# Moving one weight's magnitude sum from VectorE to ScalarE in an eight-core gated block

## What was changed

ScalarE computes the absolute value of the down weights into a tile that is not yet in use, with a running sum along each partition into `w_abs[:, 2:3]`. This stands ahead of its ternary copy of the gate weights. VectorE's reduction over the same weights is taken out. TensorE's matmul of the magnitudes and VectorE's rounding of the down weights wait for the new semaphore.

```diff
@@ tensor
             pe.wait_ge(w_qk_ready, 2)
             turn_wq(1, ring[1][:])
-            pe.wait_ge(abs_summed, 3)
+            pe.wait_ge(down_abs_ready, 1)
             pe.wait_ge(ternT_ready, 2)
             mm(ring[0][:, 0:1], ones[:], w_abs[:, 2:3], start=True, stop=True).then_inc(abs_mm, 1)
             keep_warm(6, spare_fold)
@@ scalar
             values(1)
+            act.wait_ge(down_w_in, 16)
+            nc.scalar.activation(silu[:, 0, :], ffn_in[:, 2, :], ACT.Abs,
+                                 accum_out=w_abs[:, 2:3]).then_inc(down_abs_ready, 1)
             ternary(0, ring[0][:, 0:512])
@@ vector
                                     apply_absolute_value=True).then_inc(amax_ready, 1)
-            dve.wait_ge(down_w_in, 16)
-            magnitudes(2)
             dve.wait_ge(floor_ready, 1)
             dve.wait_ge(amax_ready, 1)
             stt(unit[:, 0, :], amax[:], 1.0 / QMAX, floor[:, 0, :], ALU.mult, ALU.max).then_inc(unit_ready, 1)
@@ vector
             nc.vector.reciprocal(adeq_inv[:], adeq[:, 1, :]).then_inc(adeq_inv_ready, 1)
+            dve.wait_ge(down_abs_ready, 1)
             round_weights(2)
             down_scale()
```

More of the change, by code:

```diff
@@ L221, in flamingo_core @@
         wq_landed = [sem("wq_low_landed"), sem("wq_high_landed")]
-        pick_parts, norm_ready = map(sem, ("pick_parts", "norm_ready"))
+        pick_parts, norm_ready, down_abs_ready = map(sem, ("pick_parts", "norm_ready", "down_abs_ready"))
         pool_const, dve_const, pick_const, gates_mm, gates_ready, w_turned, w_inT_ready, w_qk_mm = map(sem, (
```

## What the kernel has to compute

```python
def _weight_quant(w):
    scale = 1.0 / jnp.clip(jnp.mean(jnp.abs(w)), 1e-05)
    wq = jnp.clip(jnp.round(w * scale), -1.0, 1.0) / scale
    return w + jax.lax.stop_gradient(wq - w)
def _bitlinear(x, w):
    return jnp.einsum('bsi,oi->bso', _act_quant(x), _weight_quant(w))
gate = jax.nn.silu(_bitlinear(x, w_gate))
up = _bitlinear(x, w_up)
return _bitlinear(gate * up, w_down)
```

## The kernel as it stood

| | before |
|---|---|
| median of 3 runs | 77.3 us (77.26 to 78.16) |
| profiled execution, its own time | 77.37 us |
| its span on the slowest core | 75.8 us |
| spans of the 8 cores | 75.2 to 75.8 us |
| busy: PE, DVE, ACT, POOL | 66.6, 59.6, 42.5, 34.7 us |
| chain that ended last | PE 48%, DVE 21%, issue 15%, ACT 10% |

### Profiler output for the unedited kernel

One profiled execution on the slowest core, in us unless ns is written; L12 is line 12 of the kernel. 1 busy time (PEld: TensorE's weight loads), 2 busy tenths in 40 slices (PEclk: granted clock), 3 DMA queues, 4 the chain that ended last, 5 costly groups with the idle time before them and its releaser, 6 DMA issues.

```text
span 75.8 us, 1961 instructions; the slowest of 8 cores (75.2 to 75.8 us)
## 1 busy us (share of the span) xinstructions
PE 66.6 (88%) x531; PEld 55.1 (73%) x531; DVE 59.6 (79%) x280; ACT 42.5 (56%) x80; POOL 34.7 (46%) x50
## 2 busy tenths in 40 slices
PE   1999999989896988998699899799999969989970
PEld 1999768887695976477567667277948958979960
DVE  1373646888887887664799999799999999999930
ACT  0704446699479835536699997979989033000000
POOL 4515700024000003201878999999969997600000
PEclk9999999999999999999999999999999999999999
DMA  0648897997000000000000000000000000000001
GB/s 0 201 118 206 259 202 160 343 290 216 24 4 0 0 9 0 0 0 4 0 0 0 4 9 4 0 0 0 0 0 0 9 0 0 4 0 0 24 11 35
DMA packets 5408, 4.05 MB, mean 53 GB/s; under 512 B 277, under 2 KB 5014, under 8 KB 5398
## 3 DMA queue, kind: packets, MB, share of 16 engines
q1 hardware_dynamic: 5110, 3.80, 18.6%
q10 hardware_dynamic: 288, 0.13, 0.6%
HBM read 3.80 MB, written 0.13 MB: 52 GB/s over the span
## 4 chain that ended last, share of the span: by engine, by line
PE 48%; DVE 21%; issue 15%; ACT 10%; DVEq 1%; ACTq 0%
PE work L710 7%; PE summed L432 7%; DVE weight L1386 6%; PE summed L724 3%; PE ring L724 3%; PE summed L737 2%; PE work L519 2%; ACT sim_hm L803 2%; DVE cand L1348 2%; DVE tail L1327 2%; PE ring L534 2%; ACT sim L803 2%; ACT splitT L803 2%; PE ring L650 1%; DVE second L1357 1%
## 5 line engine op out<-in xcount | busy, mean ns | idle before, releaser
L379 POOL TENSOR_TENSOR weight<-sim 128x1024 f32<-128x1024 f32 (+1 forms) x8 | 13.4, 1695 | 0.0
L330 POOL TENSOR_TENSOR rstd<-var_eps,mhalf 128x1 f32<-128x1 f32 x4 | 2.3, 571 | 16.5 <-DVE var_eps L1087 12.8
L710 PE MATMUL work<-ident,weight 128*128 128x128 f32 x64 | 7.5, 273 | 0.9 <-DVE weight L1386 0.9
L432 PE MATMUL summed<-warm_in 128*128 128x128 bf16 x63 | 6.9, 281 | 1.6 <-DVE warm_in L1043 1.6
L710 PEld LDWEIGHTS work<-ident,weight 128*128 128x128 f32 x64 | 7.0, 141 | 1.3 <-issue 1.3
L710 PE MATMUL summed<-ident,weight 128*128 128x128 f32 x64 | 7.6, 273 | 0.0
L710 PEld LDWEIGHTS summed<-ident,weight 128*128 128x128 f32 x64 | 7.2, 141 | 0.6
L432 PEld LDWEIGHTS summed<-warm_in 128*128 128x128 bf16 x63 | 6.1, 132 | 2.0 <-issue 1.6
L399 POOL TENSOR_TENSOR weight<-weight,mask 128x1024 uint32<-128x1024 uint32 x3 | 7.1, 2372 | 0.7 <-ACT mask L1000 0.7
L1386 DVE SCALAR_TENSOR_TENSOR weight<-ring,theta,weight 128x1024 f32<-128x1024 f32 x5 | 6.3, 1281 | 0.2
L807 ACT ACT_TABLE_LOAD x4 | 5.1, 1283 | 2.2 <-DVE warm_in L1043 2.1
(11 more groups left out here) (227 smaller groups left out, 168.4 us busy)
## 6 DMA issues: line engine op xcount, KB each, us to landing
wq_in<-in_L_ffn_wq SPq DMA_DIRECT2D x2, 512.0 KB, 8.7
down_in<-in_L_ffn_expert_down SPq DMA_DIRECT2D x1, 512.0 KB, 11.2
up<-in_L_ffn_expert_up SPq DMA_DIRECT2D x1, 512.0 KB, 11.1
ffn_in<-in_L_ffn_w_gate SPq DMA_DIRECT2D x1, 256.0 KB, 5.5
ffn_in<-in_L_ffn_w_up SPq DMA_DIRECT2D x1, 256.0 KB, 5.7
ffn_in<-in_L_ffn_w_down SPq DMA_DIRECT2D x1, 256.0 KB, 4.5
keys_in<-in_L_ffn_keys SPq DMA_DIRECT2D x1, 256.0 KB, 6.0
xin<-in_x SPq DMA_DIRECT2D x1, 128.0 KB, 3.0
```

What stands on the lines that cost most here:

```text
L379: return tt(weight[:, u, a * NK:b * NK].rearrange("p (i j) -> p i j", j=NK), half[:, 0, a:b].unsqueeze(2).broadcast_to([P, b - a, NK]), ha ...
L432: mm(to, warm_in[:], warm_in[:], start=True, stop=True, skip_group_check=True)
L710: last = mm(sums[t][:, c, :], weight[:, u, c * P:(c + 1) * P], ident[:], start=(at == 0 and c % 4 == 0), stop=(at == HEADS - 1 and c % 4 = ...
```

## On the chip

The kernel needs nearly the same time, 0.43% less.

| | before | after |
|---|---|---|
| median, 20 runs each | 77.36 us | 77.12 us |
| span of the slowest core, profiled execution | 75.8 us | 75.4 us |
| busy DVE | 59.6 us | 58.9 us |
| busy ACT | 42.5 us | 43.0 us |

The ratio of after to before is 0.9957, 95% interval 0.9939 to 0.9975. The gain is small and clear of the noise: (1 - 0.9957) x 77.36 = 0.33 us, three times the 0.11 us that was forecast as the most. The medians count every run; the ratio leaves out the slow ones, in most of which one core ran at a lower clock.

What follows compares the result with a forecast made beforehand. Where the change acts, TensorE's program order was taken to set the end, so only the VectorE handover could go: 0 to -0.11 us on the path, 77.3 - 0.1 = 77.2 us, range 76.9 to 77.6.

Steps and rivals of the forecast that it cites:

- The time: Whole kernel: 77.3 - 0.1 = 77.2 us, range 76.9 to 77.6, with chance 0.95 for within 2%.
- The move of VectorE: VectorE's roundings: removing the 0.68 us reduction at 17.30 us moves them up by about 0.35 us, to about 18.55.
- The step that failed: TensorE before the rounded-activation transposes: warm-up matmuls keep it busy until 18.94 us, so at most 0.11 us of handover goes.
- ScalarE: Idle 0.74 us before the first ternary copy: takes the sum (0.69 plus 0.19, partly overlapped), copy at most 0.15 us late.
- The way to the other side: Late ScalarE and VectorE's added wait before the down rounding cost two or three tenths: 77.6 us; over 2% slower, chance 0.03.

## Review

### Why the prediction was right or wrong

The main cause of the gain is that VectorE rounds the normalised tokens earlier, and TensorE's transposes of those tokens were waiting for that. All times in this section that are given as "behind the key transposes" count from the first weight load of TensorE's transposes of the key weights. With the sum of the down weights taken off VectorE the rounding ends 3.05 us behind the key transposes instead of 3.44, and the first weights of the token transposes are loaded at 3.17 instead of 3.56 us. Behind that point both kernels take the same time, 54.5 us to the last VectorE instruction. With a reduction of the same size put back on VectorE, and the sum still made early by ScalarE, the token transposes fell back to 3.56 us. The ratio of that kernel to the kernel before was 1.0009 (0.9983 to 1.0035); some 0.24 us of its time, or 0.003 of the ratio, comes from a pause of VectorE in the second layer whose cause is open, so the ratio alone would not prove the loss. The changed kernel has 0.9957 (0.9939 to 0.9975).

Point by point:

- *The time.* The forecast was 77.2 us and no change beyond 2%. Measured were 77.12 us and 0.43% faster. The time lay in the range. That it came within 0.1 us is in part luck: the sum started from 77.3 us for the kernel before, which measured 77.36 over 20 runs, the gain was three times the largest that was forecast, and a range of 76.9 to 77.6 holds the old time as well.
- *The move of VectorE.* Forecast: the roundings move up by about 0.35 us, not by the full 0.68 us of the reduction, since the largest magnitude still has to be handed over, at about 0.2 us. Measured: 0.39 us, with 0.11 us for the handover. This held.
- *The step that failed:* "TensorE is busy until 18.94 all the same; only the handover goes, 0.11 us at most". This term was mis-sized: the traces have 0.39 us. In the chain of the kernel before, the six matmuls that only keep TensorE busy, ahead of the token transposes, stood as work up to 18.94 us, and the forecast took that for the earliest time at which TensorE could go on. The ends of matmuls on the page are modelled. The weight loads told it better: the last load of these six ended at 18.34 + 0.43 = 18.77, and the load of the token transposes came at 19.02 after 0.25 us idle. That idle time alone is more than twice the term. With the matmul that adds up the magnitudes held back until VectorE had the inverse of the token unit, TensorE needed only 0.52 us from the load of that matmul to the load of the token transposes. Before the change that matmul loaded 2.74 us behind the key transposes. So 2.74 + 0.52 = 3.26 us, and 3.56 - 3.26 = 0.30 us is an estimate of how long the rounding alone held TensorE. The last 0.09 needs the earlier sum too.
- *The wait that was overlooked.* The forecast did not mention that the magnitudes' matmul itself stood waiting for VectorE's sum, 0.23 us idle ahead of its load. It looks like a second gain and is none by itself. With this matmul early and the rounding late (the reduction put back) the token transposes came no earlier than before, at 3.56 us. With the rounding early and this matmul held back to 2.69 us, only 0.04 us was lost (3.21 instead of 3.17).
- *ScalarE.* Forecast: the sum fits the idle 0.74 us ahead of the ternary copy of the gate weights, which comes at most 0.15 us late. Measured: it takes 0.74 us with the read of the running sum, and the copy shows no delay. With no sum made at all the token transposes came at the same 3.17 us on the cores whose weights were in time. The ratio was 0.9967, beside 0.9968 for the changed kernel run beside it, but that kernel has the unexplained pause of VectorE too, which costs 0.24 us, so the ratios cannot price the sum. The step held as far as the traces show.
- *The way to the other side.* Late ScalarE copies and a new wait on VectorE were to bring 77.6 us. Neither shows in the traces.

The cores gain 0.39 us where nothing else is late. The ratios say 0.33 us and, where the changed kernel was run once more, (1 - 0.9968) x 77.5 = 0.25 us; both intervals still hold 0.39. One reason for less is shown on single cores: where the second half of the query weights lands late, TensorE waits for that transfer ahead of the magnitudes' matmul. From the key transposes to the token transposes it then took 3.60, 3.81 and 3.84 us instead of 3.17 on the three slowest cores of one execution with no sum at all, and 3.70 us on the slowest core of one execution of the changed kernel. With the reduction put back, and so the rounding late, loads of these weights that began up to 0.64 us late cost at most 0.03 us. How often this sets the time of the slowest core was not measured.

The Trainium skill, "TensorE: Matmul & The Clock Gate", section "Step-by-step: what each phase is for", says that weight loads are pulled ahead of matmuls in flight. With the magnitudes' matmul held back, the trace agrees: the load of the token transposes starts at 18.47 us, while the six matmuls ahead of it, started at 18.19, run for 0.49 us, to 18.68 by the modelled end.

### What to carry to other kernels

Where a chain passes through filler matmuls and then a short gap, the filler can hide a wait. Look at the weight loads beside the matmuls: their idle time, 0.25 us here, shows a wait of which the chain gave only 0.11. It is not the full worth of a faster producer either, which was 0.39. Two waits on one engine that follow each other (0.23 and 0.25 us) are not added up; put one back at a time. A stretch made shorter by a few tenths of a microsecond loses the slack that covered late transfers, so look at every core for the one whose data is late. And a small edit can come with a pause somewhere else: compare the time behind the edited stretch as well before a small difference of whole times is put down to the edit.

### What the runs showed of the hardware

- The read of the running sum overlaps with its activation: 0.65 us for the absolute value over 128x512, 0.22 us for the read that starts 0.52 us behind it, 0.74 us together. VectorE's reduction of the same tile takes 0.68 us.
- The handover from VectorE's rounding to TensorE's weight load took 0.12 us wherever TensorE was ready for it: 3.44 to 3.56 us behind the key transposes in the kernel before and with the reduction put back, 3.05 to 3.17 in the changed kernel.
- The landing times of the query weights' two transfers of 512 KB differ by 1.2 to 1.3 us between cores of one execution: they landed after 8.3 and 9.1 us on core 0 of the kernel with no sum, and after 9.5 and 10.4 us on its core 7, though both cores issued them within 0.3 us of each other.
- VectorE can stand still with nothing in the profile to hold it: 0.33 us at one and the same instruction of the second layer, on all eight cores, in two of the five kernels. It cost 0.24 us: from the load of the token transposes to the last VectorE instruction these two kernels take 54.72 to 54.76 us, the others 54.49 to 54.53. The cause is open.
